# Two attention layers on one core: transposes of probabilities in row halves, some products in column strips, and a new order of the side work

### What is the reference?

```python
# x (32, 112, 256), ctx_512 (32, 375, 128), all float32, 16 heads
x = x + tanh(g_xattn[0]) * L0_xattn(layernorm(x), ctx_512)   # heads of 16
x = x + tanh(g_ffn[0])   * L0_ffn(layernorm(x))              # gates over the 32 sequences
x = x + tanh(g_xattn[1]) * L1_xattn(layernorm(x), ctx_512)   # heads of 64
x = x + tanh(g_ffn[1])   * L1_ffn(layernorm(x))              # 64 experts, top 8

def xattn(q, kv):
    qh, kh, vh = q @ Wq, kv @ Wk, kv @ Wv                    # split in 16 heads
    attn = softmax(qh @ kh.T * scale)                        # 112 x 375 per head
    return (attn @ vh) @ Wo + bo

def L0_ffn(x):                                               # a scan over the sequences
    f, i, g = sigmoid(x@wf.T + c@uf.T), sigmoid(x@wi.T + c@ui.T), tanh(x@wc.T + c@uc.T)
    c = f * c + i * g
    # ... h = tanh(x @ wo.T + c_final @ uo.T)
```

### What does the change do?

Layer 1 (`turn_pair`): two heads are transposed together; each chunk of 112 rows is transposed as two pieces, rows 64 to 111 into one bank and rows 0 to 63 into the other, and ScalarE copies each bank once for the pair. A pair now fills both banks, and the next pair waits for both copies. Queries, five of eight keys, four of six values, output, router and rank are computed with `halves`: one product as two with 64 columns of the stationary operand each. Layer 0: `gate_i` in strips of 32 columns, and one hook's place within the body moved. Both layers get new tables, with other lanes for some hooks (k0 of layer 0 goes to VectorE), and VectorE's and ScalarE's bodies run in another order.

```diff
 ORDER_A = [
-    (0, "pre", "ctxT", "dve"), (1, "post", "va1", "dve"), (2, "pre", "k0", "act"), (2, "post", "wo", "dve"),
...
-    (11, "post", "gate_g", "act"), (12, "own", "va0", "dve"), (13, "own", "r1", "act"), (15, "pre", "v01", "dve"),
+    (0, "pre", "ctxT", "dve"), (1, "post", "va1", "dve"), (3, "post", "wo", "dve"), (4, "pre", "k1", "act"),
+    (4, "pre", "k0", "dve"), (5, "pre", "xT", "dve"), (5, "post", "lnT", "act"), (6, "post", "h_in", "act"),
+    (7, "pre", "q", "dve"), (8, "post", "gate_g", "act"), (9, "pre", "v2", "dve"), (11, "post", "gate_f", "act"),
+    (12, "pre", "v01", "dve"), (13, "own", "r0", "act"), (14, "own", "r1", "act"), (14, "own", "va0", "dve"),
     (15, "post", "gate_i", "act"),
 ]
 ORDER_C = [
-    (1, "post", "va1", "dve"), (2, "own", "v11", "act"), (2, "post", "wo", "dve"), (2, "own", "v10", "act"),
...
-    (15, "own", "r1", "act"),
+    (0, "post", "va1", "dve"), (0, "own", "v11", "act"), (4, "pre", "k2", "act"), (4, "post", "wo", "dve"),
+    (5, "own", "r0", "act"), (6, "pre", "k0", "dve"), (7, "own", "v12", "act"), (8, "own", "va0", "dve"),
...
+    (15, "pre", "q1", "act"),
 ]
...
# layer 0, TensorE
+                def strips(out, of, moving, start=True, stop=True):
+
+                    for r in range(0, of.shape[1], 32):
+                        part = slice(r, min(r + 32, of.shape[1]))
+                        mm = pe.matmul(out[part, :], of[:, part], moving, start=start, stop=stop)
+                    return mm
...
+                        one = strips if g in ('i',) else pe.matmul
...
# layer 1, TensorE
+                def halves(out, of, moving, start=True, stop=True):
+
+                    for r in range(0, of.shape[1], 64):
+                        part = slice(r, min(r + 64, of.shape[1]))
+                        mm = pe.matmul(out[part, :], of[:, part], moving, start=start, stop=stop)
+                    return mm
...
-                def turn(i, n):
-                    wait_kept(pe, i, n - 1)
-                    pe.wait_ge(exped, H * i + n + 1)
+                def turn_pair(i, n):
+
+                    wait_kept(pe, i, n)
+                    pe.wait_ge(exped, H * i + n + 2)
                     for c in range(KC):
-                        mm = pe.transpose(pt_bank[n % 2][:, c * NQ:(c + 1) * NQ],
-                                          prob[:, n % RING, c * P:(c + 1) * P], ident[:NQ, :NQ])
-                    mm.then_inc(turned, 1)
+                        for m in range(2):
+                            for b, part in ((1, LOWER), (0, UPPER)):
+                                size = part.stop - part.start
+                                at = (m * KC + c) * size
+                                mm = pe.transpose(pt_bank[b][:, at:at + size], prob[part, (n + m) % RING, c * P:(c + 1) * P], ident[part, part])
+                                if c == KC - 1 and m == 1:
+                                    mm.then_inc(turned, 1)
...
-                                mm = pe.matmul(misc[:, a * NQ:(a + 1) * NQ], w["wq1"][:, c, p * P:(p + 1) * P], xT[:, c, :],
-                                               start=(c == 0), stop=(c == CC - 1))
+                                mm = halves(misc[:, a * NQ:(a + 1) * NQ], w["wq1"][:, c, p * P:(p + 1) * P], xT[:, c, :],
+                                           start=(c == 0), stop=(c == CC - 1))
...
+                        one = halves if p in (0, 1, 2, 4, 7) else pe.matmul
...
                         n = 4 * g
-                        uses.run(hooks, i, n, par, first, last)
+                        uses.run(hooks, i, n, par)
+                        turn_pair(i, n)
                         next_scores(i, par, g, last)
-                        uses.run(hooks, i, n + 1, par, first, last)
-                        turn(i, n)
-                        turn(i, n + 1)
-                        uses.run(hooks, i, n + 2, par, first, last)
-                        turn(i, n + 2)
-                        turn(i, n + 3)
-                        uses.run(hooks, i, n + 3, par, first, last)
+                        turn_pair(i, n + 2)
+                        uses.run(hooks, i, n + 1, par)
+                        uses.run(hooks, i, n + 2, par)
+                        uses.run(hooks, i, n + 3, par)
...
# layer 1, ScalarE
-                def keep_turned(i, n):
-                    act.wait_ge(turned, H * i + n + 1)
-                    room_in_pT(act, i, n)
-                    nc.scalar.copy(pT[:, (H * i + n) % PT_RING, :], pt_bank[n % 2][:, :KC * NQ]).then_inc(kept_act, 1)
+                def keep_turned(i, n, part):
+
+                    act.wait_ge(turned, H * i + n + (1 if part == LOWER else 2))
+                    room_in_pT(act, i, n + 1)
+                    size, at = part.stop - part.start, (H * i + n) % PT_RING
+                    to = pT[:, at:at + 2, :].rearrange("p m (c q) -> p m c q", c=KC)
+                    src = pt_bank[1 if part == LOWER else 0][:, :2 * KC * size].rearrange("p (m c q) -> p m c q", m=2, c=KC)
+                    nc.scalar.copy(to[:, :, :, part], src).then_inc(kept_act, 1)
```

More of the change, by code:

```diff
@@ L91, in __init__, with done_in @@
         self.n = {(lane, k): sum(x[1] == k and x[3] == lane for x in order)
-                  for lane in set(self.lane.values()) for k in ("pre", "post", "own")}
+                  for lane in set(self.lane.values()) for k in self.OFFSET}
+    OFFSET = {"pre": 1, "own": 0, "post": -1, "late": -2}
+    def done_in(self, i, kind):
+        return 0 <= i + self.OFFSET[kind] < self.n_seq
     def before(self, i, name):
         lane = self.lane[name]
[L97 to L104, removed]
-        else:
-            base = i * (pre + own + post) + (pre - post)
-            has = {"own", "post"} | ({"pre"} if not (const and i == self.n_seq - 1) else set())
+        if isinstance(i, int):
+            past = sum(self.n[lane, kind] * self.done_in(c, kind) for c in range(-1, i) for kind in self.OFFSET)
+        else:
+            past = i * sum(self.n[lane, kind] for kind in self.OFFSET) + sum(self.n[lane, kind] * by for kind, by in self.OFFSET.items())
         k = 0
@@ L110, in before @@
             if x == name:
-                return base + k
-            k += kind in has and of == lane
+                return past + k
+            k += of == lane and (not isinstance(i, int) or self.done_in(i, kind))
         raise KeyError(name)
@@ L119, in out, with run @@
         kind = next(k for _, k, x, _ in self.order if x == name)
-        return self.before(j + {"pre": -1, "post": 1, "own": 0}[kind], name) + 1
-    def run(self, hooks, i, h, par, first=False, last=False):
+        return self.before(j - self.OFFSET[kind], name) + 1
+    def run(self, hooks, i, h, par):
         for slot, kind, name, _ in self.order:
-            if (h is not None and slot != h) or name not in hooks:
+            if (h is not None and slot != h) or name not in hooks or not self.done_in(i, kind):
                 continue
[L127 to L132, removed]
+            hooks[name](i + self.OFFSET[kind], par if kind in ("own", "late") else 1 - par, self.before(i, name))
 def walk(eng, n_seq, body):
@@ L462, in place @@
         return [x for _, _, x, _ in uses.order].index(name)
[L464 to L469, removed]
+    for one, other in (("ctxT", "k0"), ("ctxT", "k1"), ("ctxT", "v01"), ("ctxT", "v2"), ("xT", "q"), ("va1", "wo"),
+                       ("wo", "lnT"), ("lnT", "gate_f"), ("lnT", "gate_i"), ("lnT", "gate_g"), ("lnT", "h_in")):
         assert place(one) < place(other)
-    last_post = later("gate_f", "gate_i", "gate_g", "h_in")
+    LAST_GATE = "gate_i"
     with ExitStack() as es:
@@ L687, in f @@
                             for c in range(CC):
-                                pe.matmul(o, w[f"w{wname}T"][:, c, m * P:(m + 1) * P], x1T[:, c, :], start=(c == 0), stop=False)
+                                one(o, w[f"w{wname}T"][:, c, m * P:(m + 1) * P], x1T[:, c, :], start=(c == 0), stop=False)
                             for c in range(CC):
-                                mm = pe.matmul(o, w[f"u{wname}T"][:, c, m * P:(m + 1) * P], w["cT"][:, c, :], start=False, stop=(c == CC - 1))
+                                mm = one(o, w[f"u{wname}T"][:, c, m * P:(m + 1) * P], w["cT"][:, c, :], start=False, stop=(c == CC - 1))
                         left(mm, f"gate_{g}")
@@ L703, in _ @@
                          "gate_f": gate("f"), "gate_i": gate("i"), "gate_g": gate("g"), "h_in": h_into}
-                uses.run(hooks, -1, None, 1, first=True)
+                uses.run(hooks, -1, None, 1)
                 pe.wait_ge(padded, 3)
@@ L740, in _ @@
                 hooks["lnT"] = busy_lnT
-                uses.run(hooks, NB, None, 0, last=True)
+                uses.run(hooks, NB, None, 0)
+                uses.run(hooks, NB + 1, None, 1)
                 turn_nothing(14)
                 pe.wait_ge(updated, 4 * NB)
-                freed(pe, NB - 1, last_post)
```

(87 more changed lines are left out.)

83 lines of the change are left out of this document (29 added, 54 removed).

### What does the profiler show before the change?

How to read it: one execution, slowest core, us unless ns; L and a number is a source line. 1 busy time by engine, 2 the same in 40 slices (tenths; PEclk the granted TensorE clock), 3 DMA queues, 4 the chain that set the end, 5 groups by cost and what they waited for, 6 DMA issues and landing times. The chain is left out here.

```text
span 2413.2 us, 62831 instructions
## 1 busy us (share of the span) xinstructions
PE 2325.0 (96%) x19918; PEld 1793.5 (74%) x19919; DVE 1545.2 (64%) x4805; ACT 1543.3 (64%) x4682; POOL 757.2 (31%) x1087
## 2 busy tenths in 40 slices
PE   7999999999999799999999999999999969999986
PEld 5787787877877466767677667676766759999975
DVE  4777777777776356666666666666666654444447
ACT  2777777777776356656666665665666637787770
POOL 2000000000000013423433433342343347777771
PEclk8999999999999999999999999999999989999998
DMA  5111111111110501111111111111111077777779
GB/s 164 37 48 48 38 48 45 45 48 38 48 46 13 168 12 54 54 36 45 54 48 34 54 52 29 54 54 30 51 54 42 29 208 225 230 229 229 216 271 378
DMA packets 156447, 217.46 MB, mean 90 GB/s; under 512 B 25273, under 2 KB 120555, under 8 KB 156179
## 3 DMA queue, kind: packets, MB, share of 16 engines
q1 hardware_dynamic: 125474, 147.26, 20.7%
q0 software_dynamic: 26544, 60.21, 7.5%
q10 hardware_dynamic: 4160, 6.55, 0.7%
HBM read 121.88 MB, written 100.42 MB: 92 GB/s over the span
## 5 line engine op out<-in xcount | busy, mean ns | idle before, releaser
L766 ACT ACTIVATE prob<-bank,nmax 112x375 f32<-112x375 f32 x512 | 291.8, 579 | 83.1 <-DVE nmax L844 79.1
L1456 ACT ACTIVATE wup<-bank,nmax 112x375 f32<-112x375 f32 x512 | 294.4, 585 | 67.7 <-DVE nmax L1560 66.4
L844 DVE TENSOR_REDUCE nmax<-bank 112x1 f32<-112x375 f32 x512 | 254.9, 540 | 68.1 <-PE bank L588 68.1
L1560 DVE TENSOR_REDUCE nmax<-bank 112x1 f32<-112x375 f32 x512 | 255.6, 541 | 29.9 <-PE bank L1257 28.7
L1884 POOL DMA_INDIRECT expert_rows<-rows,ids x248 | 237.3, 957 | 78.6 <-issue 55.6
L1462 ACT COPY pT<-bank 128x336 f32<-128x336 f32 x512 | 201.2, 450 | 58.3 <-PE bank L1264 54.2
L1020 POOL TENSOR_TENSOR stats<-stats,neg_half 112x1 f32<-112x1 f32 x64 | 35.2, 549 | 616.2 <-DVE stats L874 612.2
L1320 PE MATMUL bank<-wup,wk 128*128 128x375 f32 x512 | 207.7, 499 | 4.4 <-DVE wup L1633 3.5
L595 PE MATMUL bank<-ident,prob 112*128 112x112 f32 x1536 | 199.6, 263 | 6.6 <-ACT prob L766 1.3
L1264 PEld LDWEIGHTS bank<-ident,wup 112*128 112x128 f32 x1536 | 163.1, 142 | 56.7 <-issue 34.7
L1849 POOL TENSOR_TENSOR stats<-stats,neg_half 112x1 f32<-112x1 f32 x64 | 35.7, 558 | 538.2 <-DVE stats L1591 536.2
(11 more groups left out here) (293 smaller groups left out, 5228.3 us busy)
## 6 DMA issues: line engine op xcount, KB each, us to landing
xr<-expert_rows SPq DMA_DIRECT2D x274, 129.0 KB
wup<-expert_results SPq DMA_DIRECT2D x14, 1024.0 KB, 18.1
wdn<-expert_results SPq DMA_DIRECT2D x14, 1024.0 KB, 20.5
wdn<-in_L_ffn_W_down_dram SPq DMA_DIRECT2D x8, 1024.0 KB, 12.1
expert_rows<-nowhere SPq DMA_DIRECT2D x56, 129.0 KB, 2.8
x_and_h_in<-stage SPq DMA_DIRECT2D x32, 224.0 KB, 2.4
xt<-x_and_h_in SPq DMA_DIRECT2D x32, 224.0 KB, 3.7
context_turned<-ctxT SPq DMA_DIRECT2D x32, 187.5 KB, 2.2
```

Source lines behind the costliest of these rows:

```text
L766: nc.scalar.activation(prob[:, n % RING, :NK], s_bank[r][:NQ, :NK], ACT.Exp, bias=nmax[:, r:r + 1], accum_out=rsum[:, par, h:h + 1]).then_ ...
L844: nc.vector.tensor_reduce(nmax[:, r:r + 1], s_bank[r][:NQ, :NK], AX, ALU.max, negate=True).then_inc(maxed, 1)
L1456: nc.scalar.activation(prob[:, n % RING, :NK], s_bank[r][:NQ, :NK], ACT.Exp, bias=nmax[:, r:r + 1], accum_out=rsum[:, par, n:n + 1]).then_ ...
L1560: nc.vector.tensor_reduce(nmax[:, r:r + 1], s_bank[r][:NQ, :NK], AX, ALU.max, negate=True).then_inc(maxed, 1)
```

### How long did it take before?

| | before |
|---|---|
| measured, median | 2415.33 us |
| span of the profiled execution | 2413.2 us |
| TensorE busy | 2325.0 us (96%) |
| TensorE weight loads | 1793.5 us (74%) |
| VectorE busy | 1545.2 us (64%) |
| ScalarE busy | 1543.3 us (64%) |
| GpSimd busy | 757.2 us (31%) |

### What was predicted before the run?

TensorE was taken to bound both attention layers. Savings of 36 us (transposes), 10 (queries), 3 (other products) and 2 (layer 0), about 51 us, less 11 for new waits, took 2415 to 2375 us, range 2345 to 2408 us.

### Faster or slower?

Faster: a run takes 2.8% less time than it did.

The changed kernel takes 2347.01 us (median of 4 runs, 2345.33 to 2348.96) against 2415.40 us, a ratio of 0.9717 with a 95% interval of 0.9703 to 0.973: 68.4 us faster. Forecast were 2375 us, so the time came out inside the range, but the gain is 1.7 times the forecast one.

The account below looks back on a forecast made before the run.

Parts of the forecast that it names:

- TensorE sets the pace: Both attention layers: TensorE busy over 99% mid-layer, so time it saves comes off the end unless a new wait appears.
- Halved transposes: Layer 1, transposes of a pair of heads: 0.49 instead of 0.63 us, saving 36 us over 256 pairs.
- The 0.63 us: Layer 1: start-to-start time of six whole transposes (two heads) before the change, 105 ns each.
- plus 0.13 us for entering and leaving: Cost added to each halved pair's 0.36 us, read from layer 0's scores; without it the saving would be 69 us.
- Queries in halves: Layer 1 queries: two half records cost 102.5 ns against 112 ns for a full one, saving 10 us over 1024 records.
- the other products: Keys, values, output and router, being wider or few, were to give perhaps 3 us.
- Layer 0, forecast at 2 us: Layer 0: one gate and new slots give perhaps 2 us, hardly any idle time being left to win.
- 11 us taken off for new waits: Deduction of 11 us from the 51 us gain, for waits that a faster TensorE will meet.
- the way to slower: A pair fills both banks; waiting 0.3 us for ScalarE's two copies costs 77 us, giving 2441 us; slower had chance 0.10.

### Why was the prediction right in direction and 28 us short?

"Cut" means here how a group of TensorE instructions uses its operands: whole, in row halves (two groups of rows) or in column halves (64 columns of the stationary operand each). A boundary is a change of cut from one group to the next. A pair is the transposes of the probabilities of two heads. A lane is one of the two PSUM banks through which the side products pass; a product waits until the last result has been copied out of its lane. All figures are of layer 1 unless layer 0 is named; it walks through 32 sequences.

- **TensorE sets the pace, so a shorter TensorE shortens the kernel.** Right. In 950 us of layer 1 it is busy 948.86 us before and 945.48 us after, at a granted clock of 1.00.

- **Main cause of the measured outcome: the pieces are cheaper where pieces of one cut stand next to each other, and the new order puts them there.** With all cuts and the new order layer 1 falls from 1181.2 to 1129.1 us. Neither ingredient does it alone. The new order with everything whole makes layer 1 39.7 us longer (1220.9 us; the kernel 2448.4 us). Both cuts in the old order make it 12.2 us longer (1193.4 us; the kernel 2427.0 us). Added, these would give +52 us; together they give -52 us. The count of boundaries explains nearly all of the 104 us between: a sequence has 11 before, 12 with the new order, 30 with the cuts in the old order, but only 12 with both, 19 fewer than the parts would add up to. At the 0.157 us that one costs in a sum over all eight kernels that is 95 us in 32 sequences, and two lane waits fewer, 11 us, account for the rest.

- **Halved transposes, forecast at 36 us (0.49 instead of 0.63 us a pair).** The mechanism, both halves running at once, was right. In the changed kernel 12 transposes take 0.41 to 0.47 us where one neighbour is cut into rows too, so one half has 34 to 39 ns, where a whole one has 96 to 105 ns. Two steps were off. The 0.63 us was read from a pair that stands behind attention times values, thus at a boundary; the average pair before took 0.60 us, and takes 0.44 us after. And "plus 0.13 us for entering and leaving" was taken as a fixed price of a pair. It is a price of the boundary, and it falls on the neighbours too. Between whole groups a cut pair costs 0.52 us and up to 0.09 us more on the group ahead and on the one behind, where a whole pair costs 0.58 us: with only this cut put into the old kernel it took 2433.6 us, 0.8% slower. Next to the scores the boundary goes away for both, and the scores, which the forecast did not touch, fall from 1.45 to 1.32 us: 4 groups x 32 sequences x 0.13 = 17 us. Making the transposes whole again in the changed kernel cost 72.5 us (2419.5 us).
  The Trainium skill, "TensorE: Matmul & The Clock Gate", section "The mechanism", says that weight loads overlap matmuls in flight when they go to other groups of rows. The trace agrees for groups inside a row cut: twelve loads of some 139 ns fit in a pair of 0.41 us. At a boundary, the trace shows, a group's first load starts together with its first matmul, while between groups of one cut it starts about 0.1 us ahead.

- **Queries in halves, forecast at 10 us; the other products at 3 us.** The queries' term was low: with the queries alone in halves the kernel took 17.2 us less than with no halves at all (2394.6 to 2377.3 us), and between halved products two half records take 97 ns (1.55/16), not 102.5. The 3 us for keys, values, output and router was the worst-sized term: halving them too gave 30.3 us (2377.3 to 2347.0 us). A halved key or value product is hardly cheaper by itself (0.64 us for a key between halved ones, 0.65 us whole between whole ones in the old kernel). It is worth it because queries (1.70 to 1.55 us) and attention times values (2.47 to 2.31 us) have it as a neighbour, and because whole keys ahead of whole values cost more in the new order (0.69 to 0.80 us, where they took 0.65 us).

- **Layer 0, forecast at 2 us because it had hardly any idle time.** It gave 12.7 us, some 6 us by the order and 7 us by one gate in strips. Most of the idle time that was shown, 0.13 us a sequence or 4 us in all, went away with the new order. The strips are the neighbour effect again: the gate, now in pieces of 32 columns, stands behind attention times values, which has that cut in this layer. The gate's groups fall from 1.87 to 1.73 us a sequence, and attention times values, itself unchanged, from 2.59 to 2.47 us. A busy share of 99% did not say that the spacing was the least possible.

- **11 us taken off for new waits, and the way to slower (a pair must wait for two copies, 77 us).** The wait for the copies did not come: ScalarE makes them while the scores run, and the next pair's first load, held until the second copy has ended, still starts 0.28 us before its matmul, here in the changed kernel:

```profile
1519.13 0.78 ACT L1476 COPY pT<-bank 128x288 f32<-128x288 f32 x2
1519.97 0.68 PEld L1274 LDWEIGHTS bank<-ident,wup 48*128 48x128 f32 x12 [0.16 <-ACT pT L1476]
1520.25 0.54 PE L1274 MATMUL bank<-ident,wup 48*128 48x48 f32 x12
```

  Other waits did come, and more than 11 us of them. Shown idle time of TensorE in 950 us rose by only 3.4 us, but at four places in each sequence a group waits for its lane without showing as idle: its load starts 0.05 us after the copy that frees the bank. The kernel before has none. At an estimated 0.17 us each that is 22 us.

- **Luck in the time.** 2347.0 us lies 2 us inside the lower end of the range of 2345 to 2408 us. The gains were undersized and so were the losses. By the same sum over the eight kernels, an estimate: cut transposes 50 us, queries 20 us, other products 13 us, layer 0 13 us, less 22 us for lane waits and 5 us for one boundary more, thus 69 us, where the forecast had 36, 10, 3 and 2 us, less 11. What the new order is for, few boundaries, stood nowhere in the forecast.

- **Why the new order with everything whole is 39.7 us worse than the old.** Six groups in each sequence start right behind the copy that frees their lane, and none in the old order: 33 us by the same estimate, and one boundary more, 5 us. The same whole transposes take 5.2 instead of 4.8 us a sequence, since each pair now stands next to the scores, and the keys 5.8 instead of 5.4 us, which is mostly the waits.

- **What stays open.** No run takes the lane waits away alone, so their price rests on the sum. The old order with only the products cut was not run. Why TensorE holds back a group's first load at a boundary is not shown; that it does, and what it costs, is.

### What carries over to other kernels?

Cut small-tile groups together or not at all: order the instruction stream so that groups with the same row or column cut follow each other, and judge a cut by the start-to-start times of the group and both its neighbours, never of the group alone. Count the changes of cut in a sequence before and after, and put them into the forecast. When two parts of a change depend on each other in this way, undoing them one by one overstates each (72.5 and 47.6 us here, of 68.4 in all); also run the kernel with both undone, and the old order with the pieces. In a stretch that is 99% busy, compare the spacing of identical groups, and look whether a group's first weight load starts ahead of its matmul: where it does not, there is a boundary or a hidden wait.

### What did the runs show of the hardware that was not expected?

- A boundary between cuts costs TensorE about 0.15 us: some 0.1 us on the group ahead (output 3.45 to 3.55 us before a row cut) and 0.05 to 0.09 us on the group behind (halved queries 1.55 to 1.60 us behind a whole group, whole ones 1.79 to 1.88 us behind a cut pair). With a boundary on each side the scores rise from 1.32 to 1.45 us and attention times values from 2.31 to 2.47 us.
- Loads of 64 or 48 rows by 128 columns take as long as those of 112 rows, 139 and 138 ns against 142 ns. The Trainium skill, "TensorE: Matmul & The Clock Gate", section "LDWEIGHTS (loading the stationary operand)", says that it is the columns that count. For these transposes the trace agrees that the rows do not. Twelve such loads still fit in 0.41 us, so loads for the two groups of rows overlap. The trace's lines for the changed kernel (busy, mean ns):

```profile
L1274 PEld LDWEIGHTS bank<-ident,wup 64*128 64x128 f32 x1284 | 104.4, 139 | 0.0
L1274 PEld LDWEIGHTS bank<-ident,wup 48*128 48x128 f32 x1284 | 104.3, 138 | 73.4 <-issue 46.3 <-ACT pT L1476 17.2
L1352 PEld LDWEIGHTS bank<-ident,wup 112*128 112x128 f32 x216 | 21.4, 142 | 19.4 <-ACT wup L1498 17.6
```
